# Attention: the order of GpSimd's three operations in a step

**Trace summary.** The page is one execution under the profiler, slowest core; times in us unless marked ns, Lnnn a source line. Parts: engine busy times, 40 slices in busy tenths (PEclk is TensorE's granted clock), DMA queues, the critical chain, the costliest instruction groups (busy, mean ns, idle before and its releaser), DMA issues.

```text
span 1925.7 us, 28558 instructions
## 1 busy us (share of the span) xinstructions
PE 1792.8 (93%) x8438; PEld 1426.4 (74%) x8438; DVE 1756.2 (91%) x2194; ACT 1477.6 (77%) x2634; POOL 682.6 (35%) x439
## 2 busy tenths in 40 slices
PE   5468699997799999999999999999999999999998
PEld 3445466665578888888888888778888888888887
DVE  7649788886989999999999999989999999999998
ACT  2258688888878888888888888878888888888887
POOL 3343166652223333333333333323333333333330
PEclk9968799997699999999999999999999999999999
DMA  7410000000333333333233333323333333333341
GB/s 217 137 46 18 1 1 0 0 4 26 128 122 109 136 109 127 118 111 134 109 135 110 124 121 112 128 106 119 112 133 109 135 110 124 121 112 133 109 126 48
DMA packets 105260, 191.51 MB, mean 99 GB/s; under 512 B 13558, under 2 KB 86246, under 8 KB 88550
## 3 DMA queue, kind: packets, MB, share of 16 engines
q1 hardware_dynamic: 103166, 186.77, 28.4%
q0 software_dynamic: 2048, 4.20, 0.7%
HBM read 179.40 MB, written 11.53 MB: 99 GB/s over the span
## 4 chain that ended last, share of the span: by engine, by line
PE 79%; DVE 4%; ACT 3%; POOL 3%; issue 1%; POOLq 0%; ACTq 0%; DVEq 0%
PE f_ps_y L2112 12%; PE f_ps_h L2101 12%; PE f_ps_h L2103 12%; PE f_ps_h L2102 12%; PE f_ps_y L2115 12%; PE f_ps_y L2114 12%; POOL sm L1318 2%; PE ps_s L1478 2%; PE ps_p L1431 2%; PE ps_ko L1464 1%; ACT p_t L1245 1%; DVE left L1736 1%; DVE low L1734 1%; POOL qkn L1304 0%; PE f_ps_y L2120 0%
## 5 line engine op out<-in xcount | busy, mean ns | idle before, releaser
L2009 ACT ACTIVATE act_out<-f_ps_h,b_t 128x512 f32<-128x512 f32 x1024 | 649.7, 686 | 266.7 <-PE f_ps_h L2103 266.5
L2054 DVE TENSOR_TENSOR scaled<-act_out,c_row 128x1024 f32<-128x1024 f32 x512 | 751.7, 1468 | 43.1 <-ACT act_out L2009 42.6
L2060 DVE TENSOR_TENSOR s_lo<-scaled,s_hi 128x1024 fp32r<-128x1024 f32 x512 | 672.2, 1313 | 0.7 <-ACT s_hi L2017 0.7
L2017 ACT ACTIVATE s_hi<-scaled 128x1024 fp32r<-128x1024 f32 x512 | 542.0, 1059 | 0.4 <-DVE scaled L2054 0.4
L1915 POOL CAST w_hi<-w_raw 128x512 fp32r<-128x512 f32 x128 | 201.2, 1572 | 904.8 <-PE f_ps_y L2115 904.8
L2112 PE MATMUL f_ps_y<-s_hi,w_hi 128*128 128x512 f32 x1024 | 400.1, 391 | 0.2
L2101 PE MATMUL f_ps_h<-x_hi,w_hi 128*128 128x512 f32 x1024 | 399.3, 390 | 0.0
L2102 PE MATMUL f_ps_h<-x_lo,w_hi 128*128 128x512 f32 x1024 | 398.8, 389 | 0.0
L2103 PE MATMUL f_ps_h<-x_hi,w_lo 128*128 128x512 f32 x1024 | 398.6, 389 | 0.0
L2115 PE MATMUL f_ps_y<-s_hi,w_lo 128*128 128x512 f32 x1024 | 398.5, 389 | 0.0
L2114 PE MATMUL f_ps_y<-s_lo,w_hi 128*128 128x512 f32 x1024 | 398.4, 389 | 0.0
(11 more groups left out here) (220 smaller groups left out, 1515.6 us busy)
## 6 DMA issues: line engine op xcount, KB each, us to landing
c_row<-comb_rows SPq DMA_DIRECT2D x128, 1024.0 KB, 4.9
w_raw<-in_w SPq DMA_DIRECT2D x256, 128.0 KB, 4.3
by_slot<-b_zeros SPq DMA_DIRECT2D x1, 3072.0 KB, 13.3
b_gauss_s<-by_slot SPq DMA_DIRECT2D x12, 256.0 KB, 5.7
mixed_rows<-mixed SPq DMA_DIRECT2D x12, 256.0 KB, 2.2
out<-h SPq DMA_DIRECT2D x8, 256.0 KB, 4.4
cent<-in_centers SPq DMA_DIRECT2D x1, 1536.0 KB
neg_prec<-in_logvar SPq DMA_DIRECT2D x1, 1536.0 KB
```

Source lines behind the costliest of these rows:

```text
L2009: last = act.activation(act_out[:, r % 2, c, :], ps_h[:, r % 2, c, :], ACT.Gelu, bias=b1_t[:, c, bass.ds(e, 1)])
L2017: act.activation(s_hi[:, r % RING], scaled[:, r % RING], ACT.Copy).then_inc(hi_ready, 1)
L2054: dve.tensor_tensor(scaled[:, r % RING], act_out[:, r % 2], c_row[:, k, g * GT:(g + 1) * GT].unsqueeze(1).broadcast_to([P, HC, GT]), ALU.m ...
L2060: dve.tensor_tensor(s_lo[:, r % RING], scaled[:, r % RING], s_hi[:, r % RING].bitcast(F32), ALU.subtract).then_inc(lo_ready, 1)
```

**Starting point.**

| | before |
|---|---|
| time, median of 3 runs | 1929.18 us |
| profiled execution: its own span | 1925.7 us |
| TensorE matmul busy | 1792.8 us (93%) |
| VectorE busy | 1756.2 us (91%) |
| ScalarE busy | 1477.6 us (77%) |
| GpSimd busy | 682.6 us (35%) |
| scaling of probabilities, L1318 | 32 times, 88.1 us in all |
| normalization of queries and keys, L1304 | 32 times, 40.3 us in all, 1261 ns each |
| idle time of GpSimd before the normalization, whole attention | 115.4 us, waiting for TensorE |
| first and last start of L1318 | 240.0 and 436.5 us |

**Task.**

```python
q = _rms(jnp.concatenate([q_nope, q_rope], axis=-1), q_head_norm_w)   # 8 heads of 64
k = _rms(jnp.concatenate([k_nope, k_rope], axis=-1), k_head_norm_w)   # 2 heads of 64
scores = jnp.einsum('bhqd,bhkd->bhqk', q, k) * HD ** (-0.5)
scores = jnp.where(mask, scores, -jnp.inf)                            # causal, 256 tokens
attn_w = jax.nn.softmax(scores.astype(jnp.float32), axis=-1)
attn_out = jnp.einsum('bhqk,bhkd->bhqd', attn_w, v) + v_res
h = h + attn_out.transpose(0, 2, 1, 3).reshape(B, T, H * HD) @ W_O
```

**Modification.** In each step GpSimd now scales the probabilities of unit u-3 first, then copies the values of unit u-3, and normalizes queries and keys of unit u+2 last. The two normalizations ahead of the first step stay where they are.

```diff
             def step(u, r):
+                norm_p(u - 3, (r - 3) % 4)
+                copy_v(u - 3, (r - 3) % 4)
                 norm_qk(u + 2, (r + 2) % 4)
-                copy_v(u - 3, (r - 3) % 4)
-                norm_p(u - 3, (r - 3) % 4)
```

**Effect.** New time over old: 0.9985, so close to no change.

| | before | after |
|---|---|---|
| median of 20 runs each | 1927.68 us | 1924.18 us |
| ratio after to before, 95% interval | | 0.9985 (0.9978 to 0.9991) |
| profiled execution: its own span | 1925.7 us | 1925.3 us |

By the ratio the change takes 2.9 us off the 1927.68 us, with an interval of 1.7 to 4.2 us; the two medians lie 3.5 us apart. The spans of the two profiled executions differ by 0.4 us only. The attention's first scores, ahead of anything that the change touches, happened to start 0.68 us later in the profile after (224.43 against 223.75 us), so the gain has to be read inside the attention.

The account below looks back on a forecast made before the run. The prediction took GpSimd's scaling to hold TensorE once a pair, with VectorE's copy of the queries nearly as late. 12 pairs gain 2.5 us, the first steps lose perhaps 0.3, net about 2.1: 1927.1 us, range 1924.6 to 1929.8.

Parts of the forecast that it names:

- the 0.2% that had the chance of 0.80: Whole kernel's time: within 0.2% of before 0.80, faster by over 0.2% 0.16, slower by over 0.2% 0.04.
- the scaling could start about 3.9 us earlier: Steady attention, GpSimd: put first, the scaling can start some 3.9 us earlier, ending TensorE's wait of 0.34 us a pair.
- only 0.2 us of the 0.34 us of waiting would come back: Steady attention: scores also need VectorE's copy of the queries, nearly as late, so a pair gains about 0.2 us.
- the normalization, 3.60 us later, has room in the steady part: Steady attention, GpSimd: normalization comes about 3.60 us later, but the keys' transpose reads it only after the probabilities' transpose.
- it would be late once in the first steps: First attention steps: reciprocals come late, and normalization behind a wide scaling holds the keys once, perhaps 0.3 us.
- The sum of 2.1 us: Whole kernel: net gain of about 2.1 us, from 2.5 us in 12 pairs less perhaps 0.3 us in the first steps.
- the experts behind the attention would only start earlier: Experts behind the attention: bound by TensorE, they should only start earlier.
- the normalization might be late in every pair and cost up to 5 us: Strongest opposing case, attention: normalization reaches the keys' transpose late in every pair, 16 times 0.3 us; time 1934 us.

Follow-up runs that it names:

- a second series: The changed kernel run again with no edit, beside the kernel before on one chip: 1921.84 us, ratio 0.9987 (0.9976 to 0.9999).

**Why the prediction held.**

The main cause of the gain: once in each pair of attention steps (one unit of 128 keys, narrow, and one of 256, wide) TensorE waited for GpSimd's scaling of the wide probabilities. With the scaling ahead of the normalization that wait is gone, and two pairs take 25.99 us where they took 26.37. Over the 13 pairs from the third wide unit's scores to the last wide unit's this is 170.85 - 168.48 = 2.37 us, most of the gain; the kernel as a whole became 2.9 us faster (ratio 0.9985, 0.9978 to 0.9991), and 2.5 us in a second series (0.9987, 0.9976 to 0.9999).

The forecast of 1927.1 us was 2.1 us under 1929.18 us, the median of three executions of the kernel before. Over 20 executions that kernel's median was 1927.68 us, so the changed kernel's 1924.18 us lies 0.4 us under the stated range, 1924.6 to 1929.8. Put on the forecast's own footing, 1929.18 x 0.9985 = 1926.3 us, it lies inside, and the gain of 0.15% is within the 0.2% that had the chance of 0.80.

Point by point:

- That the scaling could start about 3.9 us earlier. Counted from the wide scores of its pair, it started 8.39 us behind them before and 4.59 us after, 3.8 us earlier, and it now ends 3.35 us ahead of its reader, TensorE's transpose of the probabilities. The wait that held it up was that of the normalization for TensorE's transpose of the queries; by the kernel's semaphore (step u waits for q_turned to reach u+1) this is the transpose for unit u, whose buffer unit u+2 takes over, and not for unit u+1.
- That only 0.2 us of the 0.34 us of waiting would come back, because the scores, which follow on TensorE, also need VectorE's copy of the queries, and that is nearly as late as GpSimd. This held: 0.19 us a pair, with the scores 0.05 us behind that copy where they had been 0.27 us behind. Three runs show it. With the value copy alone moved ahead, the scaling started only 0.24 us sooner behind its normalization, and two pairs still fell to 25.99 us; so the 3.8 us aren't what counts, only the first 0.2 of them. With VectorE's maximum of the wide units cut by 1.07 us (it left out 128 of their 256 keys) the kernel before stayed at 26.36 us for two pairs, while the changed kernel fell to 24.89 us. So GpSimd set the length of the pair before, and VectorE sets it after.
- That the normalization, 3.60 us later, has room in the steady part. It ends 2.8 us ahead of the keys' transpose.
- That it would be late once in the first steps (from the first scores of all to the third wide unit's), for about 0.3 us. It was: the keys' transpose waited 0.36 us for it, and the first steps took 0.22 us longer (27.48 against 27.26 us, in an execution whose wide scores there had the same granted clock, 0.70). With the value copy alone moved they took 27.19 us.
- The sum of 2.1 us (its terms, 2.5 less 0.3, make 2.2): 2.37 us from one execution less 0.22 from another are 2.15 us inside the attention. The whole kernel's 2.9 us has 2.15 in its interval of 1.7 to 4.2; the rest can't be told from scatter. The sum took 12 pairs at 0.2 us, 2.5 us. Of the 13 measured, twelve gained 0.20 us each on average and the last nothing: there the scores had stood 0.06 us behind VectorE's copy before the change too.
- That the experts behind the attention would only start earlier. From the last wide scores to the end of the span it is 1503.8 us before and 1503.9 us after. Over six profiled executions of this kernel and its variants that stretch lay between 1502.5 and 1505.4 us, a scatter as large as the gain.
- That the normalization might be late in every pair and cost up to 5 us. The changed kernel shows no such wait in the steady part.

One behaviour that could have upset the sum did not come up. The scaling now runs beside another stretch of VectorE's work than before (statistics, two copies out of PSUM, the start of the maximum), and a wide scaling takes 3.60 us as it did, the copy of the queries 0.68 us as it did. The Trainium skill, "SBUF — State Buffer", section "Who interferes with whom", says that VectorE contends with GpSimd when it has two inputs in SBUF while GpSimd reads there, or in its two-port modes, where the one that issues first blocks the other for its whole instruction. By that rule nothing had to lengthen here: the VectorE instructions beside the scaling have at most one input in SBUF, and the copies read PSUM. The trace agrees that nothing lengthened: 3.60 and 0.68 us, as before.

What the runs did not settle is the clock in the first steps. In one execution of the changed kernel the wide scores there ran at a granted clock of 0.50 and took 3.79 us, in another at 0.70 and took 2.75 us; the order of instructions ahead of them on TensorE was the same. It cost that execution 1.04 us against the other, about half of what the change brings.

**What to carry to other kernels.**

A wait in the profile need not come back whole: what is late next, at the waiting instruction or at one that follows it on its engine, sets the limit. Here TensorE waited at its transpose of the probabilities, and the next late input was one of the scores behind it; so look at the arrival of every input of the instructions that follow, too. Of 0.34 us of waiting 0.19 us came back, and moving the copy of 0.29 us alone did as much for the pair as moving the scaling of 3.60 us. And where the gain is a few tenths of a microsecond in a loop, measure the loop's period in the trace: over two pairs it repeated to 0.01 us here, while whole executions of one kernel spread over 7 to 9 us.

**What was not expected of the hardware.**

The start of the attention's first scores, ahead of anything that the changes touch, lay between 218.78 and 224.43 us in six profiled executions. This spread, 5.65 us, is about twice the effect of the change, and its cause stays open.

TensorE's granted clock in the first steps differed from one execution to the next of the same kernel, 0.50 and 0.70 at the same sixteen products; at full clock, in the steady part, sixteen such products took 2.00 us.
